# Pairwise scatters, and the masks of the kept tiles on VectorE, in an attention and expert kernel

### Which function is being tuned?

```python
x = x + xattn(layernorm(x), ctx, ctx, ...)      # Wo, bo behind it
# expert layer, on layernorm(x)
probs = softmax(xn @ router_w)
expert_gate, expert_index = top_k(probs, 2)
v = xn_repeated @ (wv * sv)[expert]             # 128 -> 512
y = gelu(xn_repeated @ (w * s)[expert])         # 128 -> 512
out = (v * y) @ (w1 * s1)[expert]               # 512 -> 128
x = x + sum(expert_gate * out, over the 2 experts)
```

### Which lines change?

Three things. The scatters of the last group wait, at every even block, until both blocks of the pair before have landed, as those of the third group do already; before, each waited for the block two before it. The scatters of results wait at every odd tile for the tile just before it, and at even tiles for none; before, each waited for the tile two before it. The masks of the three kept tiles are made by DVE, in six pieces behind the tiles 26 to 31, and no longer by POOL; of the last adds, `add_pairs(3)` comes ahead of `add_rows(2)`, which moves behind the last tile.

```diff
--- before.py
+++ after.py
@@ -52,7 +52,6 @@
 COVER = [(TOP * TOKENS * t // NT + E * (P - 1)) // P for t in DONE[:-1]]
 KEPT = 3
 SENT = TILES - KEPT
-OWNERS = 27
 LAST = NT - DONE[-2]
 assert COVER[-1] <= SENT and LAST * TOP == G
 assert REGION % P == 0
@@ -621,11 +620,9 @@
                         pool.wait_ge(pos_ready, n + 2)
                     rows, pos = rows_of[set_of(n)], pos_of[set_of(n)]
                     for m in range(first, end):
-                        if n == EARLY_G and m and m % 2 == 0:
+                        if n >= EARLY_G and m and m % 2 == 0:
                             for half in scattered[n]:
                                 pool.wait_ge(half, 16 * (m // 2))
-                        if n >= MID_G and m >= 2:
-                            pool.wait_ge(scattered[n][m % 2], 16 * (m // 2))
                         pool.indirect_dma_start(
                             out=routed[:, :],
                             out_offset=bass.IndirectOffsetOnAxis(ap=pos[:, m % TOP, m // TOP:m // TOP + 1], axis=0),
@@ -666,33 +663,16 @@
                 scatters(NG - 2, 6, G * TOP)
                 scatters(NG - 1, 0, G * TOP)
 
-                def owners(n):
-
-                    c = (SENT + n) % XB
-                    pool.wait_ge(xs_loaded[c], 16 * ((SENT + n) // XB + 1))
-                    pool.tensor_copy(kept_dest[:, n:n + 1], xs_i[:, c, P:P + 1]).then_inc(token_step, 1)
-                    pool.wait_ge(token_step, 2 * n + 1)
-                    if n:
-                        pool.wait_ge(whose_ready, n)
-                    pool.tensor_scalar(not_before[:, :], token_rows[:, :], kept_dest[:, n:n + 1], 0.0,
-                                       ALU.subtract, ALU.is_le).then_inc(token_step, 1)
-                    pool.wait_ge(token_step, 2 * n + 2)
-                    pool.tensor_tensor(whose[:, n, :], not_before[:, 0:LAST * P], not_before[:, 1:],
-                                       ALU.subtract).then_inc(whose_ready, 1)
-
                 pool.wait_ge(cleared, 16)
-                pool.wait_ge(tokens_set, 1)
                 for t in range(SENT):
                     pool.wait_ge(yo_ready, t + 1)
-                    if t >= 2:
-                        pool.wait_ge(y_sent[(t - 2) % XB], 16 * ((t - 2) // XB + 1))
+                    if t % 2:
+                        pool.wait_ge(y_sent[(t - 1) % XB], 16 * ((t - 1) // XB + 1))
                     pool.indirect_dma_start(
                         out=expert_out[:, :],
                         out_offset=bass.IndirectOffsetOnAxis(ap=xs_i[:, t % XB, P:P + 1], axis=0),
                         in_=yo[:, t % XB, :], in_offset=None,
                         bounds_check=last_dest, oob_is_err=False).then_inc(y_sent[t % XB], 16)
-                    if 0 <= t - OWNERS < KEPT:
-                        owners(t - OWNERS)
 
             @block.scalar
             def _(act):
@@ -1586,11 +1566,32 @@
                     dve.wait_ge(pair_sum, n + 1)
                     v.tensor_tensor(at, at, part, ALU.add).then_inc(fin_ready, 1)
 
-                FINAL = {33: (lambda: add_pairs(0),), 34: (lambda: add_rows(0),), 35: (lambda: add_pairs(1),),
-                         36: (lambda: add_rows(1), lambda: add_pairs(2)), 37: (lambda: add_rows(2),)}
+                def kept_from(n):
+
+                    c = (SENT + n) % XB
+                    if n:
+                        dve.wait_ge(whose_ready, n)
+                    else:
+                        dve.wait_ge(tokens_set, 1)
+                    dve.wait_ge(xs_loaded[c], 16 * ((SENT + n) // XB + 1))
+                    v.tensor_copy(kept_dest[:, n:n + 1], xs_i[:, c, P:P + 1]).then_inc(token_step, 1)
+                    dve.wait_ge(token_step, 2 * n + 1)
+                    v.tensor_scalar(not_before[:, :], token_rows[:, :], kept_dest[:, n:n + 1], 0.0,
+                                    ALU.subtract, ALU.is_le).then_inc(token_step, 1)
+
+                def kept_whose(n):
+
+                    dve.wait_ge(token_step, 2 * n + 2)
+                    v.tensor_tensor(whose[:, n, :], not_before[:, 0:LAST * P], not_before[:, 1:],
+                                    ALU.subtract).then_inc(whose_ready, 1)
+
+                FINAL = {26: (lambda: kept_from(0),), 27: (lambda: kept_whose(0),), 28: (lambda: kept_from(1),),
+                         29: (lambda: kept_whose(1),), 30: (lambda: kept_from(2),), 31: (lambda: kept_whose(2),),
+                         33: (lambda: add_pairs(0),), 34: (lambda: add_rows(0),), 35: (lambda: add_pairs(1),),
+                         36: (lambda: add_rows(1), lambda: add_pairs(2)), 37: (lambda: add_pairs(3),)}
                 ffn_steps(dve, ffn, 4, {6: late_ends, 7: late_tiles, 8: late_passed, 9: late_experts, 10: late_offsets, 11: late_rows}, late=FINAL)
 
-                add_pairs(3)
+                add_rows(2)
                 add_rows(3)
                 add_pairs(4)
                 _, part, at = pair_of(4)
```

### Where does the old version spend its time?

The page is one execution under the profiler, slowest core; times in us unless marked ns, Lnnn a source line. Parts: engine busy times, 40 slices in busy tenths (PEclk is TensorE's granted clock), DMA queues, the critical chain, the costliest instruction groups (busy, mean ns, idle before and its releaser), DMA issues.

```text
span 239.0 us, 6269 instructions
## 1 busy us (share of the span) xinstructions
PE 222.4 (93%) x1855; PEld 211.9 (89%) x1855; DVE 183.5 (77%) x437; ACT 130.8 (55%) x361; POOL 146.4 (61%) x165
## 2 busy tenths in 40 slices
PE   7997999999799979799799999999999999999995
PEld 6895889999698969798599999888999999999994
DVE  2799769988988998999966776787566565666784
ACT  2414455765876686456587865444555554555430
POOL 6967444574469868897877355746654333697230
PEclk9998899999999999999999999999999999999999
DMA  4989999999920000001131033111333300000726
GB/s 115 298 154 361 387 268 323 372 378 380 379 95 25 14 22 33 25 11 45 50 92 45 23 77 83 44 40 53 102 106 98 82 21 25 23 23 28 263 77 191
DMA packets 25954, 31.25 MB, mean 131 GB/s; under 512 B 2572, under 2 KB 17328, under 8 KB 25794
## 3 DMA queue, kind: packets, MB, share of 16 engines
q1 hardware_dynamic: 20380, 24.63, 33.2%
q0 software_dynamic: 2432, 4.77, 6.3%
q10 hardware_dynamic: 3110, 1.47, 2.2%
HBM read 16.26 MB, written 14.85 MB: 130 GB/s over the span
## 4 chain that ended last, share of the span: by engine, by line
PE 49%; DVE 18%; POOL 12%; issue 9%; DMA 5%; DVEq 3%; ACT 2%; SPq 1%; POOLq 0%; ACTq 0%
PE bank L1146 22%; PE bank L1165 11%; PE bank L1018 6%; POOL routed L629 5%; PE bank L1065 4%; DVE qk L1298 4%; POOL pv L365 2%; DMA pv<-expert_out 2%; PE bank L1130 1%; DVE g_tile L1516 1%; PE bank L1027 1%; DVEq L1513 1%; DVE pv L365 1%; DVEq L1532 1%; DVE yo L1534 1%
## 5 line engine op out<-in xcount | busy, mean ns | idle before, releaser
L689 POOL DMA_INDIRECT expert_out<-yo,xs x36 | 36.5, 1013 | 35.1 <-DVE yo L1534 19.2
L365 POOL TENSOR_TENSOR pv<-probs,ctx_sb 128x1408 f32<-128x1408 f32 x14 | 40.1, 2866 | 22.8 <-DVE probs L1349 22.8
L629 POOL DMA_INDIRECT routed<-rows,pos x32 | 36.1, 1128 | 16.8 <-DMA routed<-rows,pos 7.9
L1146 PE MATMUL bank<-xsT,g_tile 128*128 128x128 f32 x312 | 42.0, 278 | 1.7 <-DVE g_tile L1516 1.6
L1165 PE MATMUL bank<-w_sb,hid 128*128 x312 | 41.5, 276 | 0.1
L1146 PE MATMUL bank<-xsT,v_tile 128*128 128x128 f32 x312 | 41.2, 275 | 0.0
L1146 PEld LDWEIGHTS bank<-xsT,g_tile 128*128 128x128 f32 x312 | 37.9, 192 | 3.2 <-DVE g_tile L1516 2.9
L1516 DVE TENSOR_TENSOR g_tile<-g_sb,g_scale 128x512 f32 x39 | 27.0, 695 | 16.8 <-issue 8.9
L1165 PEld LDWEIGHTS bank<-w_sb,hid 128*128 128x128 f32 x312 | 38.0, 192 | 0.4 <-issue 0.4
L1298 DVE TENSOR_TENSOR qk<-bank,ctx_ig 128x2048 f32<-128x2048 f32 x16 | 36.5, 2284 | 2.1 <-ACT ctx_ig L715 1.8
L1146 PEld LDWEIGHTS bank<-xsT,v_tile 128*128 128x128 f32 x312 | 38.0, 192 | 0.0
(11 more groups left out here) (197 smaller groups left out, 325.1 us busy)
## 6 DMA issues: line engine op xcount, KB each, us to landing
routed<-pad_rows SPq DMA_DIRECT2D x4, 2080.0 KB, 20.4
xs<-routed SPq DMA_DIRECT2D x39, 65.0 KB, 1.9
g_sb<-in_L_ffn_w_dram SPq DMA_DIRECT2D x1, 2048.0 KB, 12.6
g_scale<-in_L_ffn_s_dram SPq DMA_DIRECT2D x1, 2048.0 KB, 17.4
v_sb<-in_L_ffn_wv_dram SPq DMA_DIRECT2D x1, 2048.0 KB, 29.1
pv<-expert_out SPq DMA_DIRECT2D x3, 512.0 KB, 4.9
x_sb<-in_x_dram SPq DMA_DIRECT2D x4, 256.0 KB, 6.0
ctx_sb<-in_ctx_dram SPq DMA_DIRECT2D x4, 256.0 KB, 6.3
```

The source lines that it names most:

```text
L365: return eng.tensor_tensor(pv[:, b, g0:g1, :, :], probs[:, b, :, g0:g1].rearrange("p h g -> p g h").unsqueeze(3).to_broadcast([P, many, H, ...
L629: pool.indirect_dma_start(out=routed[:, :], out_offset=bass.IndirectOffsetOnAxis(ap=pos[:, m % TOP, m // TOP:m // TOP + 1], axis=0), in_=r ...
L689: pool.indirect_dma_start(out=expert_out[:, :], out_offset=bass.IndirectOffsetOnAxis(ap=xs_i[:, t % XB, P:P + 1], axis=0), in_=yo[:, t % X ...
L1146: mm = nc.tensor.matmul(psum[:, n * P:n * P + P], weights[:, c % 2, n * P:n * P + P], xsT[:, c % 2, :], start=True, stop=True)
```

### How fast was the old version?

| what | value |
|---|---|
| time, median of 3 | 240.46 us (239.65 to 240.85) |
| the profiled execution's own time | 240.75 us |
| its span | 239.0 us |
| granted TensorE clock, mean | 0.993 of full speed |
| busy: PE, DVE, POOL, ACT | 222.4, 183.5, 146.4, 130.8 us |
| indirect scatters of results (L689) | 36, mean 1013 ns, 36.5 us in all |
| indirect scatters of routed rows (L629) | 32, mean 1128 ns, 36.1 us in all |

### What was expected?

TensorE was taken to set the pace in the last third, one tile every 2.79 us. Sum: 240.46, less 0.5 (stall), plus 0.3 (last adds), plus about 0.2 (chance of a late pair): 240.5 us, range 239.5 to 242.8.

### Did it help?

Run time went up by 3.9%.

The changed kernel takes 249.73 us (median of 10 runs, 247.95 to 250.84), the kernel before 240.29 us in the same sessions (239.55 to 241.22). The ratio is 1.0393, 95% interval 1.0364 to 1.0421: 9.4 us slower. The span of the profiled execution is 248.1 us, its mean granted TensorE clock 0.972, where before showed 239.0 us and 0.993.

A forecast was written before the change was run, and what follows sets the result against it.

The forecast's parts named there:

- the price of a pair: Result scatters on GpSimd: waiting for the pair's second costs a further issue of about 1.3 us, so 3.7 to 4.3 us a pair.
- the middle taken from it: Scatter of result 30, fourteen pairs later: between 213.8 and about 219 us, halfway about 216, just early enough to avoid the stall.
- the stall: Near the end, masks on GpSimd delay result 30's scatter and TensorE idles about 0.5 us; without those masks this can go.
- the prediction's own start of the first pair: Start of the result scatters on GpSimd: the last group's pairs move the first pair to about 157.4 us.
- The price of being late: Result 30 at pairs of 4.3 us: 2.2 us later than now, the stall grows by as much, 242.9 us.
- The strongest way to slower: Result scatters: pairs at 4.3 us bring result 30 out 2.2 us later, 242.9 us; chance of slower overall 0.30.
- The last group's pairs: Scatters of the last group on GpSimd: their pairs move the first result scatter from 151.30 to about 154.4 us.
- The small terms: Near the end: 0.5 us won by the stall going, about 0.3 us lost by the new order of the last adds.
- VectorE's mask pieces: Masks on VectorE: a piece at most about 0.7 us, each tile leaves it about 1 us; no new stall expected.
- The add behind the last tile: Behind the last result: an add of 0.68 us where one of half the width stood, about 0.3 us more.

### Why was the prediction wrong?

The forecast was 240.5 us (239.5 to 242.8) and no change; the measured time is 249.73 us, 9.4 us slower. The main cause is the rule that each result scatter of an odd tile waits for the landing of the scatter just issued. With that rule alone put back to "wait for the one two before", and everything else of the change kept, the kernel took 239.95 us, 0.9986 of the kernel before. The later start that the pairs of the last group bring makes the loss larger, but only together with this rule: with the last group's old rule back and the results still in pairs the kernel took 243.91 us, some 4 us of the loss.

**The step that failed is the price of a pair and the middle taken from it.** Result 30, the scatter of tile 30, is the last one that the first read of the results waits for. The prediction gave 3.7 to 4.3 us a pair and put result 30 halfway in its range of 213.8 to 219 us, at about 216, "just early enough to avoid the stall". Measured, fourteen pairs lay between the scatters at 157.93 and 221.89, that is 4.57 us each, and result 30 left at 223.16. The lower end of the range had no support: the timeline before already showed 2.97 us from the start of a scatter to the start of the one that waited for it (158.48 to 161.45), and 1.27 us from a scatter's start to that of a next one that waits for nothing (158.48 to 159.75), 4.24 us together. The line for the latter, from POOL's timeline before:

```profile
159.75 0.97 POOL L689 DMA_INDIRECT expert_out<-yo,xs  x1 [0.30 <-issue]
```

With these two times, and the prediction's own start of the first pair at 157.4, result 30 comes to 157.4 + 14 x 4.24 + 1.27 = 218.0 us: 2 us behind the 216 that was to avoid the stall, and near the upper end of the prediction's range. The other 5.1 us are a start 0.5 us later and pairs longer than 4.24 us, ten of the fourteen 4.3 to 4.6 us and four 5.0 to 5.3; what lengthened those was not isolated.

Per tile the measured pair is 2.28 us against the 2.79 us that TensorE needs, so POOL wins back 0.5 us a tile. With both old rules (only the masks and adds changed) the scatters of tiles 4 to 18 took 1.73 us each (158.26 to 182.46), which wins back 1.06. POOL starts the results with a backlog because it is busy with routed rows, until 151 us before and 154.4 us after the change; with the old rule for results it had caught up by tile 20 to 24, with the pairs it was still 10 us behind at result 30.

The Trainium skill, "DMA: Bandwidth & Descriptors", section "Anatomy of one DMA — SWDGE (gpsimd) path", gives a DMA from GpSimd a fixed cost of about 2.0 us, most of it the wait until the write is confirmed. This case's trace agrees: a result scatter of 64 KB (128 rows of 512 bytes) landed a median 2.3 us after its issue. "Perfetto Trace Analysis", section "DMA Instruction — SWDGE (GPSIMD)", of the Trainium skill adds that the profiler's end of such an instruction is the end of the making of descriptors. The trace agrees as far as it goes: the record of a scatter on POOL ended 0.97 us after its start, and the scatter landed after 2.24 us. For the pace neither the 0.97 nor the 2.3 us counts, but the 3.0 us from a scatter's start to the start of the one that waits for it (187.58 to 190.60).

**The price of being late was too low.** The strongest way to slower was told rightly, later results and a longer stall, but at 2.2 us late and 242.9 us, itself just outside the range given. Result 30 was 6.4 us late (223.16 instead of 216.72). Against the run with only the masks and adds changed (span 238.4 us), the span of 248.1 us is 9.7 us longer. Of these, 7.1 us are there when TensorE comes out of its 7.55 us gap at the late read: the gate products of tile 36 start at 231.25 instead of 224.16. Another 2.35 us come in this one tile, which took 5.14 us from its first gate product to the next tile's instead of 2.79, nearly all of it at a granted clock of 0.50; the sum had no term for a lower clock. About 0.3 us more come in the last tiles.

**The last group's pairs were judged rightly in their delay and cost nothing by themselves.** The first result was expected at about 154.4 us and left at 154.72. With these pairs, but the old rule for results, the time was 239.95 us. Together with the results' pairs they do cost: with the results in pairs and the last group by its old rule the kernel took 243.91 us, with both in pairs 249.73. Where the pace of the results leaves no room to win the delay back, the later start reaches the end: the first result left 4.6 us later with both (150.12 against 154.72), and result 30 5.2 us later (217.96 against 223.16).

**The small terms held in the trace; in the time they cancel.** The stall of TensorE of about 0.5 us, at the first add of results that were read back, does go when the masks leave POOL, and VectorE's mask pieces (0.14, 0.36 and 0.42 us) held nothing. The add behind the last tile lengthened the way from the last result to the end of the span from 4.25 to 4.61 us, where 0.3 us was said. Masks and adds alone measured 240.09 us, a ratio of 1.0008 (0.9988 to 1.0029), so these two nearly cancel, as the sum had them.

**That VectorE is held by the late read explains less than it seems to.** With the adds of read results moved behind tile 36 and the scatters left as changed, TensorE's gap was gone and the time still 247.9 us: the last scatters, each behind the landing of another, then the last read and the adds, end almost as late, though TensorE was done 11 us before the end of that run.

### What carries over to other kernels?

A queue of scatters that wait for landings has a pace. Here it was 3.0 us over 2 scatters, 1.5 us at best, where each waits for the one two before, and 1.27 + 3.0 us over 2 scatters, 2.1 us at best, where every second one waits for the one just issued. Work it out from the timeline before, with the released instruction's start and not the landing of one quiet scatter, and compare it with the pace of the engine that feeds it: what counts is how fast the backlog shrinks, not that the pace is still above the feeder's. A rule that takes the wait off every second scatter and puts the other one on its direct neighbour reads like the same depth of two, but it empties the queue before every pair.

A delay that is harmless behind a fast queue adds in full behind a slow one, so two parts of a change that touch the same queue have to be priced together.

### What did the runs show of the hardware?

The time from a result scatter's start to the start of the one that waits for it is about 3 us at best whether another scatter was issued in between (158.48 to 161.45, 2.97 us, in the kernel before) or not (187.58 to 190.60, 3.02 us, in the changed one). In these places a second scatter in flight did not lengthen that time, so waiting for the one two before gives 1.5 us a scatter at best, and pairs that empty the queue 2.1 us at best (4.29 us for two).

Scatters issued while the 512 KB reads of the results ran were followed far later by the one that waited for them: 227.43 to 233.71, 6.28 us in the changed kernel, with the reads issued from 225.79 on. The run with only the last group's old rule put back shows the same (222.23 to 228.60, reads from 220.59 on), and so does the kernel before (219.82 to 227.30, reads from 219.46 on). That the reads are the reason was not tested.

After a gap of 7.55 us TensorE's granted clock had fallen, and its next 16 products took 3.79 us instead of 1.79. After a gap of only 3.06 us, in the run with the last group's old rule put back, the 8 products after it took 2.08 us instead of 1.06, with a granted clock of 0.72 from 224 to 230 us and of 1.00 in the 7 us before.
